# Result banks in pairs by tile, the attention output transposed by DMA, and weight sums begun in stage one

**Profile.** How to read it: one execution, slowest core, us unless ns; L and a number is a source line. 1 busy time by engine, 2 the same in 40 slices (tenths; PEclk the granted TensorE clock), 3 DMA queues, 4 the chain that set the end, 5 groups by cost and what they waited for, 6 DMA issues and landing times.

```text
span 1233.2 us, 18293 instructions; the slowest of 8 cores (1207.8 to 1233.2 us)
## 1 busy us (share of the span) xinstructions
PE 1149.2 (93%) x5410; PEld 523.8 (42%) x5410; DVE 689.4 (56%) x1386; ACT 416.3 (34%) x705; POOL 307.4 (25%) x373
## 2 busy tenths in 40 slices
PE   4799999899989989979999988799999999999998
PEld 2344444344434434434444433344444444444443
DVE  3567664244434457667777633356655565666662
ACT  2224230234444222222222222344444445544441
POOL 3300001312212112222323241133322332233310
PEclk9989999999999999989999998999999999999999
DMA  9949624969999978999899696934444454455543
GB/s 291 324 124 258 190 83 115 236 140 259 253 233 258 244 162 218 201 193 228 224 214 211 173 222 133 229 96 124 116 116 133 112 150 128 120 123 118 116 118 96
DMA packets 222865, 218.33 MB, mean 177 GB/s; under 512 B 176544, under 2 KB 176544, under 8 KB 222768
## 3 DMA queue, kind: packets, MB, share of 16 engines
q1 hardware_dynamic: 188016, 94.42, 35.9%
q0 software_dynamic: 34464, 121.69, 35.6%
q10 hardware_dynamic: 288, 1.05, 0.3%
HBM read 146.84 MB, written 29.36 MB: 143 GB/s over the span
## 4 chain that ended last, share of the span: by engine, by line
PE 68%; DMA 14%; DVE 6%; issue 5%; ACT 3%; SPq 2%; DVEq 0%; POOL 0%; ACTq 0%; POOLq 0%
PE pb L580 26%; PE pb L573 25%; PE pb L531 13%; DMA stg<-w_c 6%; PE pb L619 2%; DMA w1q_sp<-stg 2%; SPq L383 2%; ACT pr L1020 2%; DMA tin<-stg 1%; DMA w2q_sp<-stg 1%; DVE fb L792 1%; DVE stg L879 1%; DVE stg L874 1%; DMA pt<-pr 1%; DMA stg<-x_keys 1%
## 5 line engine op out<-in xcount | busy, mean ns | idle before, releaser
L580 PE MATMUL pb<-big,pt 128*128 128x512 bf16 (+1 forms) x2048 | 472.3, 382 | 16.7 <-DMA pt<-pr 14.9
L573 PE MATMUL pb<-big,tin 128*128 128x512 bf16 (+1 forms) x2048 | 478.7, 384 | 1.6 <-DMA tin<-stg 1.6
L580 PEld LDWEIGHTS pb<-big,pt 128*128 128x128 bf16 x2048 | 200.8, 98 | 263.2 <-issue 25.1
L573 PEld LDWEIGHTS pb<-big,tin 128*128 128x128 bf16 x2048 | 202.4, 99 | 247.0 <-issue 15.2
L1020 ACT ACTIVATE pr<-fb,st 128x512 bf16<-128x512 f32 x128 | 90.5, 708 | 258.3 <-DVE st L800 248.6
L814 DVE SCALAR_TENSOR_TENSOR fb<-pb,st,big 128x512 f32<-128x512 f32 x128 | 95.7, 749 | 122.6 <-PE pb L573 119.7
L792 DVE TENSOR_SCALAR_CACHE_REDUCE fb<-pb 128x512 f32<-128x512 f32 x128 | 87.7, 686 | 109.8 <-PE pb L573 98.7
L439 POOL DMA_DIRECT2D stg<-w_c x128 | 68.5, 536 | 308.1 <-DVE stg L879 135.5
L1044 ACT ACTIVATE fb<-fb 128x512 f32<-128x512 f32 x128 | 80.2, 628 | 175.6 <-DVE fb L814 174.1
L531 PE MATMUL pb<-xnT,wk 128*128 128x512 bf16 x512 | 115.9, 387 | 2.5 <-ACT xnT L984 2.5
L1039 ACT ACTIVATE pr<-fb,st 128x512 f16<-128x512 f32 x128 | 92.0, 800 | 28.3 <-DVE st L836 28.3
(11 more groups left out here) (84 smaller groups left out, 702.1 us busy)
## 6 DMA issues: line engine op xcount, KB each, us to landing
stg<-w_c POOLq DMA_DIRECT2D x128, 512.0 KB, 6.5
x<-x_keys SPq DMA_DIRECT2D x30, 512.0 KB, 6.2
tab<-rope_c SPq DMA_DIRECT2D x32, 256.0 KB, 4.1
partial<-xr SPq DMA_DIRECT2D x16, 512.0 KB, 5.8
stg<-x_keys POOLq DMA_DIRECT2D x16, 512.0 KB, 5.9
xr<-partial POOLq DMA_DIRECT2D x16, 512.0 KB, 4.0
big<-x_keys POOLq DMA_DIRECT2D x16, 512.0 KB, 5.1
out<-xr SPq DMA_DIRECT2D x15, 512.0 KB, 2.8
```

What stands on the lines that cost most here:

```text
L573: mm = e.matmul(FB[k % 4][:], tin[t % 2][:, j * 128:(j + 1) * 128], (big0[:, c * 4096 + j * 512:c * 4096 + (j + 1) * 512] if t < 16 else w ...
L580: return e.matmul(OB[h][:], pt[:, c * 512 + s * 128:c * 512 + (s + 1) * 128], (big1[:, c * 4096 + s * 1024 + h * 512:c * 4096 + s * 1024 + ...
```

**Old kernel.**

| | before |
|---|---|
| median of 3 runs | 1235.7 us (1229.25 to 1239.2) |
| profiled execution: its time / its span | 1234.93 us / 1233.2 us |
| spans of the 8 cores | 1207.8 to 1233.2 us |
| TensorE busy / VectorE busy / ScalarE busy | 1149.2 / 689.4 / 416.3 us |
| TensorE granted clock, slowest core | 0.975 |
| chain that ended last | PE 68%, DMA 14%, DVE 6%, issue 5%, ACT 3% |
| PE busy from 850 to 1233 us (most of stage three) | 378.2 of 383 us, clock 1.00 |
| PE busy from 308 to 700 us (stage two, four stretches) | 367.5 of 392 us, clock 0.97 to 0.98 |
| PE busy from 31 to 100 us | 58.9 of 69 us, clock 0.90 |

**Reference program.**

```python
def reference(hidden_states, Wq, bq, Wk, bk, Wv, bv, w1, b1, w2, b2, gamma, beta):
    xn = (x - mean) / sqrt(var + 1e-5)                    # x: 4 x 4096 x 1024, f32
    t = rope_table(4096, f32)                             # sin/cos, 512 wide
    q = xn @ Wq.T + bq ;  q = q * t + rotate_every_two(q) * t
    k = xn @ Wk.T + bk ;  k = k * t + rotate_every_two(k) * t
    attn = softmax(q @ k.T / sqrt(512)) @ (xn @ Wv.T + bv)
    h = layernorm(xn, gamma, beta)
    h = gelu(qlinear(h, w1, b1))                          # w1: 4096 x 1024
    ffn = qlinear(h, w2, b2)                              # w2: 1024 x 4096
    return x + attn + ffn
# qlinear: rows rounded to 8-bit integers, weights to -1, 0, 1
# after scaling by the mean of |w| over the whole matrix
```

**Patch.**

- Result banks: `OB` (two banks for the result of "second") and `VB` (two for the product with Wv) become `RP`, two pairs taken in turn by tile. Result and Wv product of one tile use the same pair.
- `ob` is transposed by DMA into `obT`. The transposes on TensorE and the copy on VectorE are gone; the Wv product moves from behind chunk 0 of "second" to behind chunk 5, and its eviction to the end of VectorE's iteration.
- 19 of the 64 weight pieces are loaded into the x buffers (and one spare) late in stage one and summed by ScalarE there. The other 45 are summed in tiles 0 to 5 by a new plan (at most nine a tile).
- In tiles 6 to 13 VectorE quantises 8 pieces behind the evictions: one in each of slots 4, 5 and 6, three behind slot 7, the Wv eviction, then two more.
- Stage one: query units 0 to 3 of piece 0 come ahead of key units 0 to 3 of piece 1; loads of tiles 4 to 7 stand behind two Wq loads; the first three units are split into two halves of 256 rows; six row tiles are transposed by DMA, where it was twelve.

```diff
-BASE = tuple(sum(16 if g < 4 else 8 for g in POS[:p]) for p in range(9))
-UNITS = [(p, s) for p in range(8) for s in range(BASE[p + 1] - BASE[p])]
+UNITS = (key_units(0) + query_units(0, 0, 4) + key_units(1, 0, 4) + query_units(0, 4, 8) + key_units(1, 4, 8) + query_units(1)
+         + key_units(2) + key_units(3) + query_units(3) + key_units(4) + key_units(5) + query_units(5)
+         + key_units(6) + key_units(7))
-STATS = {13: (4,), 14: (5,), 15: (6, 7), 16: (8,), ...
+STATS = {7: (4,), 8: (5,), 9: (6, 7), 20: (8,), ...
-TRANS_AT = {15: (4, 5, 6, 7), 26: (8,), 28: (9,), ...
+TRANS_AT = {9: (4, 5), 11: (6, 7), 28: (8,), 29: (9,), ...
-PE_ROWS = [n for n in range(32) if n < 8 or n % 4 < 2]
-ABS_STEP = (1, 1, 2, 2, 2, 2, 2, 1)
-QUANT_STEP = {6: (0, 0, 1, 1, 1, 1, 1, 1), 7: (1, 1, 1, 1, 1, 2, 1, 1), 8: (1, 1, 1, 1, 1, 2, 1, 1)}
+PE_ROWS = [n for n in range(32) if n < 8 or n >= 20 or n % 4 < 2]
+EARLY_PIECES = sorted([(48 + 7 * m, 41 + 7 * m, 8) for m in range(7)]
+                      + [(77 + 9 * m + i, 69 + 8 * m + i, i) for m in range(2) for i in range(4)]
+                      + [(90 + i, 79 + i, 4 + i) for i in range(4)])
+EARLY = len(EARLY_PIECES)
+ABS_PLAN = ((0, 5), (4, 5), (4, 5), (4, 5), (4, 5), (4, 0))
+ABS_SEQ = [(i, act) for i, (on_act, on_dve) in enumerate(ABS_PLAN) for act in [1] * on_act + [0] * on_dve]
+QUANT_TILES = range(6, 14)
+QUANT_SLOT = {4: 1, 5: 1, 6: 1, 7: 5}
...
-        FB, OB, VB = pb[0:4], pb[4:6], pb[6:8]
+        FB, RP = pb[0:4], (pb[4:6], pb[6:8])
+        early = x + [pad]
...
             @blk.sync
+                load_wq(0)
+                load_wq(1)
+                for n in range(4, 8):
+                    load_x(n)
+                for pi in range(2, 8):
                     load_wq(pi)
...
                     for c in range(8):
                         transpose(i, c)
+                    if 1 <= i <= 16:
+                        t = i - 1
+                        e.wait_ge(p_oa, 2 * t + 2)
+                        if t:
+                            e.wait_ge(p_wvm, 2 * t)
+                        for h in range(2):
+                            e.dma_start_transpose(
+                                out=obT[:, h * 512:(h + 1) * 512].rearrange("p (s q) -> p s q", s=4),
+                                in_=ob[:, h * 512:(h + 1) * 512]).then_inc(p_obt, 16)
+                    if 2 <= i <= 17:
+                        t = i - 2
+                        e.wait_ge(p_wev, 2 * t + 2)
+                        e.dma_start(out=part_d[t * 128:(t + 1) * 128, :], in_=xr[t % 2][:]).then_inc(p_st[t % 2], 16)
...
             @blk.gpsimd
+                def second_tab(b):
+                    e.wait_ge(a_ev, unit(0, True, 2 * b + 1) + 1)
+                    e.dma_start(out=tab[b][:], in_=d["rope_c"][4 * POS[1] + b]).then_inc(a_tab1[b], 16)
...
+                e.wait_ge(p_tr[7], 16)
+                for m in range(8):
+                    e.wait_ge(p_ws[m % 4], 16 * (m // 4 + 1))
+                    e.tensor_copy(wv[:, m * 1024:(m + 1) * 1024], wst[m % 4]).then_inc(p_wvc, 1)
+                    load_piece(m + 4)
...
             @blk.tensor
                 e.wait_ge(a_c, 16)
-                for n in range(4):
-                    xn_transposes(n)
-                for u in range(96):
-                    product(u)
+                xn_transposes(0)
+                xn_transposes(1)
+                e.wait_ge(a_xnT, 2)
+                product(0, slice(0, 256))
+                product(1, slice(0, 256))
+                xn_transposes(2)
+                xn_transposes(3)
+                product(2, slice(0, 256))
+                e.wait_ge(a_xnT, 4)
+                for u in range(3):
+                    product(u, slice(256, 512)).then_inc(a_mm, 1)
+                for u in range(3, 96):
+                    product(u).then_inc(a_mm, 1)
...
                 def second(t, c):
-                    if c == 0 and 1 <= t <= 16:
-                        e.wait_ge(p_oa, 2 * t)
-                    if c == 0 and t > 16:
-                        e.wait_ge(p_od, 2 * (t - 16))
+                    if c == 0 and 2 <= t <= 17:
+                        e.wait_ge(p_wev, 2 * (t - 1))
+                    if c == 0 and t >= 18:
+                        e.wait_ge(p_od, 2 * (t - 17))
...
-                def out_transposes(t):
-                    e.wait_ge(p_oa, 2 * t + 2)
-                    if t:
-                        e.wait_ge(p_wev, 2 * t)
-                    else:
-                        e.wait_ge(a_xnT, 20)
-                    dst = VB[1].bitcast(BF16)
-                    for j in range(8):
-                        tr = e.transpose(dst[:, j * 128:(j + 1) * 128], ob[:, j * 128:(j + 1) * 128], identb[:])
-                    tr.then_inc(p_otr, 1)
-
                 def out_product(t):
-                    e.wait_ge(p_ot, t + 1)
+                    e.wait_ge(p_obt, 32 * (t + 1))
...
                 for i in range(30):
-                    front(i + 1, 0)
-                    front(i + 1, 1)
-                    if 1 <= i <= 16:
-                        out_transposes(i - 1)
-                    front(i + 1, 2)
...
-                    front(i + 1, 3)
+                    for c in range(4):
+                        front(i + 1, c)
...
                     for c in range(8):
                         second(i, c)
-                        if c == 0 and 1 <= i <= 16:
+                        if c == 5 and 1 <= i <= 16:
                             out_product(i - 1)
...
             @blk.vector
+                    for k in abs_of(i, 0):
+                        abs_sum(k)
+                    for k in quant_chunks(i, 7)[:3]:
+                        quantize(k)
+                    if 1 <= i <= 16:
+                        value_evict(i - 1)
+                    for k in quant_chunks(i, 7)[3:]:
+                        quantize(k)
...
             @blk.scalar
+                def early_load(k):
+                    slot = EARLY_PIECES[k][2]
+                    if early_turn(k) > 1:
+                        e.wait_ge(p_abA, max(j for j in range(k) if EARLY_PIECES[j][2] == slot) + 1)
+                    elif slot < 8:
+                        e.wait_ge(a_xn, applied(24 + slot))
+                    e.dma_start(out=early[slot][:], in_=wsrc(k)).then_inc(a_es[slot], 16)
+
+                def early_sum(k):
+                    slot = EARLY_PIECES[k][2]
+                    piece = early[slot]
+                    e.wait_ge(a_es[slot], 16 * early_turn(k))
+                    e.activation(out=piece[:], in_=piece[:], func=AF.Abs, accum_out=wsum[:, k:k + 1]).then_inc(p_abA, 1)
...
-                            for k in abs_chunks(i, c):
-                                if k % 2 == 0:
-                                    abs_sum(k)
+                        for k in abs_of(i, 1):
+                            abs_sum(k)
```

More of the change, by code:

```diff
@@ L216, in build_nc @@
         a_tab = [sem(f"a_table_loaded{i}") for i in range(4)]
+        a_tab1 = [sem(f"a_second_table_loaded{i}") for i in range(4)]
         a_warm = sem("a_sqrt_input_set")
@@ L223, in build_nc @@
         a_xnv = sem("a_xn_made_dve")
+        a_xt = [sem(f"a_xn_transposed_by_dma{i}") for i in range(2)]
+        a_es = [sem(f"a_early_piece_loaded{i}") for i in range(9)]
         a_trx = sem("a_xn_transposed")
-        a_xt = [sem(f"a_xn_transposed_by_dma{i}") for i in range(2)]
         a_xnT = sem("a_xnT_evicted")
@@ L284, in build_nc, with slot_range, abs_of, abs_turn @@
         p_cx = sem("p_ffn_row_centred")
[L287 to L294, removed]
-        def quant_chunks(i, c):
-            k0 = sum(sum(quant_step(j)) for j in range(6, i)) + sum(quant_step(i)[:c])
-            return range(k0, k0 + quant_step(i)[c])
+        def slot_range(first, slots, count, c):
+            a = min(sum(slots.get(j, 0) for j in range(c)), count)
+            b = min(sum(slots.get(j, 0) for j in range(c + 1)), count)
+            return range(first + a, first + b)
+        def abs_of(i, act):
+            return [n for n, (j, a) in enumerate(ABS_SEQ) if j == i and a == act]
+        def abs_turn(n):
+            return sum(a == ABS_SEQ[n][1] for _, a in ABS_SEQ[:n + 1])
+        def quant_chunks(i, c):
+            return slot_range(8 * (i - 6), QUANT_SLOT, 8, c) if i in QUANT_TILES else ()
+        def abs_load(n):
+            return 8 + n
+        def quant_load(k):
+            return 8 + len(ABS_SEQ) + k
         with nc.Block("layer") as blk:
@@ L304, in load_x @@
                     t = tile_at(n)
[L305 to L306 removed]
+                    if n == 11:
+                        e.wait_ge(a_xnv, 1)
                     elif 8 <= n:
@@ L336, in _ @@
                     load_tab(0, b)
-                for pi in range(8):
+                load_wq(0)
[3 more added lines that the diff above has]
+                for pi in range(2, 8):
                     load_wq(pi)
-                for n in range(4, 12):
+                for n in range(8, 20):
                     load_x(n)
```

(110 more changed lines are left out.)

170 lines of the change are left out of this document (80 added, 90 removed).

**Effect.** New time over old: 1.0254, so slower.

| | before | after |
|---|---|---|
| median (all runs) | 1236.1 us (1229.3 to 1239.2, 4 runs) | 1309.5 us (1256.6 to 1349.0, 4 runs) |
| ratio after / before | | 1.0254, 95% interval 1.0171 to 1.0336 |
| profiled execution: time / span | 1234.9 / 1233.2 us | 1256.6 / 1255.0 us |
| mean span of the eight cores, profiled | 1219.0 us | 1242.1 us |
| clock, slowest core | 0.975 | 0.969 |

In two of the four runs after, in some of nearly every kernel here, and in the profiled executions of the kernels with only the stores put back and with only TensorE's transposes, one die ran at a lower clock; the ratios leave such runs out (two of four remain after), the medians do not. The change made the kernel 2.5% slower, where 3% faster was forecast.

The account below looks back on a forecast made before the run. TensorE was taken to bound the kernel, busy 1149 of 1233 us, with only gaps before 850 us winnable. Terms -8 - 2 - 2 - 22 - 7 + 3 = -38 us gave 1198 us, range 1180 to 1222.

Parts of the forecast that it names:

- the forecast gain of 38 us: Whole kernel: sum of the savings in stage one and stage two, less 3 us for added transposes; 1198 us expected.
- Part of the idle will come back ... I take 22 of the 34 us: Stage two: idle before the `ob` transposes and Wv product goes, some returns at the transposed probabilities; 22 us gained.
- the 34 us: TensorE's idle placed in stage two's tile loop: 25.9 us before the `ob` transposes, 8.4 us before the Wv product.
- The 25.9 us of waits before the transposes: Stage two's tile loop: TensorE standing still before its transposes of `ob`, over nine waits.
- The turn from stage two to three, and stage three, I expect unchanged: End of stage two and all of stage three: no gain or loss expected.
- Stage one, forecast at 12 us gained less 3 for transposes: Stage one: 8 us idle filled, 2 us faster matmuls, 2 us earlier start, against 3 us for six more row tiles.
- The gap at the second piece: Stage one: transposes of tiles 4 to 7 wait for ScalarE, 9.6 us idle; the new unit order fills 8 us.
- The first product: Start of stage one: splitting the first three units starts the products perhaps 2 us earlier.
- The rival named for a slower kernel: Eight tiles: quantising burst's store waits delay Wv eviction and chunk 0 of "second", 7 us each; 1254 us, slower at 0.06.

**Why the prediction was wrong.**

**The main cause.** TensorE got no more to do (5354 matmuls and transposes instead of 5410, busy 1148.3 us instead of 1149.2), but three orders of issue that came with the change put new waits in front of it. Undone together (the stores of the last two attention rows one iteration earlier, GpSimd's new wait ahead of the Wv casts removed, the attention output transposed by TensorE instead of DMA), they bring the kernel from 1.0254 of the time before to 0.9979 (0.9943 to 1.0016). The stores put back alone gave 1.0142 (1.0062 to 1.0221, beside 1.0171 to 1.0336 for the changed kernel). Adding the removed wait gave 1.0108, and adding TensorE's transposes 0.9979. That undoes the loss; why the forecast gain of 38 us is not there either is told below, by the waits that a burst of VectorE's put in place of the old ones.

**"Part of the idle will come back ... I take 22 of the 34 us": this step failed.** The prediction held that the DMA transpose of the attention output would land within the chunks of scores and products that TensorE does meanwhile. That slack was 22.8 us. In the stretch where weight pieces are loaded the transpose took 29.9 us from the evicted result to landing, in the tile looked at: 11.8 us until SyncE, in order, had issued the eight transposes of probabilities ahead of it, and 18.1 us to issue and land. The waits before the old transposes went away, and 13.2 us came back for this one as a mean of the cores, all between 310 and 460 us; after that it landed in time. With the other two parts undone, going from DMA back to TensorE took the ratio from 1.0108 to 0.9979. Of the 34 us, 8.4 stood at tile 17, in the turn that the prediction called unchanged, and not in the loop.

The Trainium skill, "VectorE: DVE Perf Modes", section "The three transpose paths", puts a 128x128 transpose at 390 ns by TensorE and 1309 ns by DMA. The same page of the Trainium skill, section "Rules for kernel authors", advises TensorE where the destination may be PSUM. The advice agrees with this case; as to the figures, here eight blocks by TensorE took 0.44 us from start to start, and one DMA of four blocks took 6.9 us as a median over the kernel.

**The slowest core was taken for the kernel.** The 25.9 us of waits before the transposes were core 6's. On core 0 they were 9.5, and as a mean of the eight 18.4. Three of the eight had as much to win (25.9 to 27.4 us), the other five less (9.5 to 19.2), while every one of them got some 17 us of new waits for VectorE's evictions of the first feed-forward product and 19 to 32 us for its evictions of scores.

**"The turn from stage two to three, and stage three, I expect unchanged": this step failed too, both ways.** Tile 15 got about 7 us shorter: of the 13.2 us of waits for transposed probabilities about 8 stood there, and they are gone. The loads for stage three go out 10 to 13 us into that tile instead of 2.4, and its transposes land in 3.5 us where they took 23.0. Waits for the first transposed feed-forward rows rose from 0.5 to 6.1 us. But the stores of the attention rows to DRAM (the partial rows) moved one iteration later, and that was in the diff. GpSimd loads the next feed-forward row in order behind a load that waits for the store, ScalarE normalises it in order in front of the gelu, and VectorE and TensorE follow: 20.8 and 20.5 us of waiting on ScalarE, 10.1 and 9.1 on TensorE. The kernel before had the same chain once, 11.3 us on ScalarE and the 8.4 us on TensorE. With the stores put back TensorE's waits for VectorE's evictions there went from 17.6 to 2.0 us as a mean, and the wait of 8.4 did not return.

**Stage one, forecast at 12 us gained less 3 for transposes, lost 4: this step failed too.** The gap at the second piece was mis-sized: its idle time fell from 10.1 to 6.0 us as a mean of the cores, 4 us where 8 were forecast. The first product came 5.7 us earlier, where 2 were forecast. At unit 28 the changed kernel was some 9 us ahead (80.6 us against 89.9, slowest cores). Then that lead was spent by a wait that the prediction did not have: row tiles 10 and 11, whose normalisation the change moved from units 24 and 25 to 28 and 29, were still on their way through the DMA when piece 2 began at unit 32. In the timeline of TensorE, before and after:

```profile
89.90 0.61 PE L545 MATMUL pb<-identb,big 128*128 128x128 bf16 x8
```

```profile
80.61 0.61 PE L619 MATMUL pb<-identb,big 128*128 128x128 bf16 x8
...
93.25 10.47 PE L605 MATMUL pb<-xnT,wk 128*128 128x512 bf16 x40 [6.40 <-DMA xnT<-big]
```

The wait is 7.3 us as a mean, and 40 matmuls behind it took 10.3 us where 8.6 is the pace. With 2.6 us for the six more row tiles on TensorE the lead is gone. The causes are read from the traces; none of this was tried alone.

**The rival named for a slower kernel was half right.** It said that VectorE's burst of five quantised pieces would wait for its stores and, through the Wv eviction and the pair of banks, hold back the next result. The burst does wait for its stores, 3.2 us at a time, but what it holds back are the score evictions: 14.7 us of TensorE's waits as a mean between 460 and 735 us, where the waits ahead of the old transposes had been 8.7. So in these tiles the burst took more than the change had given. With the burst spread one piece to a slot these waits fell to 0.2 us and tiles 6 to 14 took 285.8 us instead of 304.3, yet the kernel took 1.0277 of the time before. Tile 15 had grown from 37.1 to 52.4 us: GpSimd issues the loads for stage three behind the last quantised piece, so they then start 2 to 7 us into tile 15 instead of 10 to 13, and that tile's transposes landed in 17.8 us instead of 3.5. The burst costs time in one place and saves it in another; that the loads slow the transposes is read from the traces and was not tried alone.

**Between tiles 2 and 3 the prediction named nothing.** The diff has GpSimd wait for the last transposed chunk of tile 0. The waits for the first probabilities, 4.0 us as a mean, went with it; but it held the weight pieces behind it, and VectorE stood in five sums in a row, some 14 us lost between those tiles. Without the wait alone the kernel took 1.0201, the intervals overlapping: the waits for VectorE between those tiles were gone, and 7.1 us of waits for the DMA transpose of the attention output took their place. With the stores, the wait and the DMA transposes undone the stretch took 32.9 us, where it took 46.7 after the change and 31.5 before (cores with complete records).

**What stays open.** The banks in two pairs, the late Wv product and the early weight sums were never undone; together, with the burst and with stage one as changed, they end at 0.9979, no difference that can be told from none in the slowest core. The average core did gain: its span, over the eight runs of each kernel that the ratio uses, was 1207.9 us against 1214.3, 0.5% less. As a mean of the cores of its profiled execution, that kernel starts tile 19 at 829.9 us instead of 840.7, though its scores of tile 0 start 5 us later: stage two and the turn gain something there. How much each of the three brings was not tried.

**What to carry to other kernels.**

- When a change moves a transfer or a wait in a queue's program order, follow that queue to whoever stands behind it, up to the engine that binds: a store that is free in itself held back a load, a normalisation, a gelu, an eviction and TensorE, 10 us twice.
- A delay can shield: a burst that made one engine late also kept sixteen loads out of the way of the transposes that TensorE needed. Before spreading such a burst, look at what is issued behind it.
- Slack counted in TensorE's chunks must be set against issue plus landing time in that stretch, not the median of the whole kernel: a DMA transpose of 4 us elsewhere took 17 where weight loads ran.
- Read a forecast gain off all eight cores; a wait of 26 us on the slowest core was 9.5 on the fastest.

**What the runs showed of the hardware.**

- A DMA transpose lands later where other loads run: 4.0 us as a median over the changed kernel for the probabilities, 17.4 us between 310 and 340 us, where the loads of 512 KB took 13.4. They were issued by SyncE and the loads by GpSimd. The Trainium skill, "DMA: Bandwidth & Descriptors", section "Issuing engines are not separate DMA queues", says that DMAs of all issuing engines run on the same 16 engines and interleave; the trace agrees.
- SyncE's issue of one 128x512 transpose took 1.2 us at the median over the changed kernel and up to 7.9 where weight loads ran. Eight in a row went out in 11.4 to 12.4 us at the turn to stage three, and in 16.4 to 30.8 us between 250 and 430 us.
- A long gap costs more than itself: behind a wait of 10.8 us sixteen matmuls took 6.4 us from start to start instead of 3.5, at a granted clock of 0.50.
